# Down products of four batches side by side in TensorE's column tiles, in place of four chunks of one batch

## The edit

Batches are taken in groups of four. The down product of a whole group is made at once: each of the four column tiles holds one batch (its B twice over, 32 columns), and each tile adds up all 16 chunks of its batch in PSUM. So no partial sums have to be copied or added, and `total`, `spread` and `keep_part` are gone. VectorE splits v of the four batches in one pass of five operations in place of four operations per batch; the row layout then needs each batch's terms at four places, and ScalarE copies them there (`place`, four copies of 32 x 128 per batch). The order of the terms of A in the stack changes to match. y is kept in eight slots in place of four, as a group's down product waits for the whole group and its up products come a group later. The order of mixes, down and up products, of additions and of loads and stores follows. The end has one down product for the last four batches, then their four up products.

```diff
-V_TERM = [1, 1, 1, 2, 2, 2, 3, 3]
-A_TERM = [1, 2, 3, 1, 2, 3, 1, 2]
+A_TERM = [1, 1, 2, 2, 3, 3, 1, 2]
...
-    LEAD = SLOTS + 2
+    GROUP = TILES
+    NG = N // GROUP
+    X_SLOTS = GROUP
+    Y_SLOTS = 2 * GROUP
+    Z_SLOTS = GROUP
...
-        b_sel = [sb(f"b_sel{s}", [P, CHUNKS * R]) for s in range(2)]
+        b_sel = [sb(f"b_sel{t}", [P, CHUNKS, 2, R]) for t in range(GROUP)]
...
+            def turn(i):
+
+                ahead, behind = GROUP * (i + 1), GROUP * (i - 1)
+                load(ahead, 0)
+                load(ahead + 1, 1)
+                store(behind, 0)
+                load(ahead + 2, 2)
+                store(behind + 1, 1)
+                load(ahead + 3, 3)
+                store(behind + 2, 2)
+                store(behind + 3, 3)
...
-            def down(b, k):
-
-                pe.wait_ge(y_kept, GROUPS * (b + 1))
-                pe.wait_ge(b_ready, b + 1)
-                wait(pe, v_step, 3 * b - 1)
-                for q in range(CHUNKS // TILES):
-                    for t in range(TILES):
-                        c = q * TILES + t
-                        last = nc.tensor.matmul(part_cols[Q * t:Q * t + R, :], b_sel[k % 2][:, c * R:(c + 1) * R],
-                                                y_sb[k][:, c * D:(c + 1) * D], start=(q == 0),
-                                                stop=(q == CHUNKS // TILES - 1), tile_position=(0, Q * t))
-                last.then_inc(part_made, 1)
-
-            def total(b):
-
-                pe.wait_ge(part_kept, b + 1)
-                nc.tensor.matmul(v_cols, spread[:, :, :].rearrange("p j r -> p (j r)"), part_sb[:, :],
-                                 start=True, stop=True).then_inc(v_made, 1)
+            def down(i, half):
+
+                pe.wait_ge(y_kept, BANKS * GROUP * (i + 1))
+                pe.wait_ge(b_ready, GROUP * (i + 1))
+                for c in range(CHUNKS):
+                    for t in range(GROUP):
+                        last = nc.tensor.matmul(
+                            v_cols[Q * t:Q * t + Q, :], b_sel[t][:, c, :, :].rearrange("p o r -> p (o r)"),
+                            y_sb[GROUP * half + t][:, c * D:(c + 1) * D], start=(c == 0), stop=(c == CHUNKS - 1),
+                            tile_position=(0, Q * t))
+                last.then_inc(down_made, 1)
...
-            def step(b, k, landed):
-
-
-                mix(b, k, 0, landed)
-                down(b - 1, (k - 1) % SLOTS)
-                up(b - 2, (k - 2) % SLOTS)
-                mix(b, k, 1)
-                total(b - 1)
-                mix(b, k, 2)
-                mix(b, k, 3)
-
+            def group(i, half):
+
+                b, behind, landed, s = i * GROUP, (i - 1) * GROUP, i * 16 + 16, GROUP * half
+                mix(b, s, 0, landed)
+                mix(b, s, 1)
+                down(i - 1, 1 - half)
+                mix(b, s, 2)
+                mix(b, s, 3)
+                mix(b + 1, s + 1, 0, landed)
+                mix(b + 1, s + 1, 1)
+                up(behind, 0)
+                mix(b + 1, s + 1, 2)
+                mix(b + 1, s + 1, 3)
+                mix(b + 2, s + 2, 0, landed)
+                up(behind + 1, 1)
...
+                up(behind + 2, 2)
...
+                up(behind + 3, 3)
+                mix(b + 3, s + 3, 3)
...
-            with pe.Fori(1, BODIES) as i:
-                for k in range(SLOTS):
-                    step(i * SLOTS + k, k, i * 16 + 16)
-            up_by_bank(N - 2, SLOTS - 2)
-            down(N - 1, SLOTS - 1)
-            total(N - 1)
-            up_by_bank(N - 1, SLOTS - 1)
+            group(1, 1)
+            with pe.Fori(1, NG // 2) as p:
+                group(p * 2, 0)
+                group(p * 2 + 1, 1)
+            down(NG - 1, 1)
+            up(N - 4, 0)
+            up(N - 3, 1)
+            up_by_bank(N - 2, 2)
+            up_by_bank(N - 1, 3)
...
+            def place(i, t, last):
+
+                if last:
+                    act.wait_ge(v33_made, i + 1)
+                    nc.scalar.copy(v_terms[t][3 * Q:, :], v_33[Q * t:Q * t + Q, :]).then_inc(v_placed, 1)
+                else:
+                    act.wait_ge(v12_made, i + 1)
+                    for q in range(3):
+                        nc.scalar.copy(v_terms[t][Q * q:Q * q + Q, :], v_12[Q * t:Q * t + Q, :])
...
+            def group(i, half):
+
+                b, s = i * GROUP, GROUP * half
+                keep(b, s, 0)
+                keep(b, s, 1)
+                keep(b, s, 2)
+                place(i - 1, 0, False)
+                place(i - 1, 0, True)
+                keep(b, s, 3)
+                for t in range(1, GROUP):
+                    keep(b + 1, s + 1, t - 1)
+                    place(i - 1, t, False)
+                    place(i - 1, t, True)
+                keep(b + 1, s + 1, 3)
...
+            def split_v(i):
+
+                dve.wait_ge(down_made, i + 1)
+                wait(dve, v_placed, GROUP * i)
+                nc.vector.tensor_copy(v_first[:, :], v_cols).then_inc(v1_made, 1)
+                dve.wait_ge(v1_made, i + 1)
+                nc.vector.scalar_tensor_tensor(out=v_12[:, :], in0=v_first[:, :], scalar=minus_odd[:, 0:1],
+                                               in1=v_cols, op0=ALU.mult, op1=ALU.add).then_inc(v12_made, 1)
+                nc.vector.tensor_tensor(v_rest[:, :], v_cols, v_first[:, :], ALU.subtract).then_inc(rest_split, 1)
+                dve.wait_ge(rest_split, i + 1)
+                nc.vector.tensor_copy(v_second[:, :], v_rest[:, :]).then_inc(v2_made, 1)
+                dve.wait_ge(v2_made, i + 1)
+                nc.vector.tensor_tensor(v_33[:, :], v_rest[:, :], v_second[:, :], ALU.subtract
+                                        ).then_inc(v33_made, 1)
...
+            def group(i, half):
+
+                split_v(i)
+                for k in range(GROUP):
+                    finish(i * GROUP + k, GROUP * half + k, i * 16)
+                    pick_a(i * GROUP + k + 2, k % 2)
```

More of the change, by code:

```diff
@@ L59, in cond_mix_adapter_kernel @@
     PARTS = 2
-    bank_of = [n % Y_BANKS for n in range(SLOTS * GROUPS)]
-    bank_of[-1] = 1
+    bank_of = [n % Y_BANKS for n in range(Y_SLOTS * BANKS)]
     def bank_user_before(n):
@@ L70, in bank_user_before, with finished_before @@
         return n - m
-    def banks_before(b):
-        return WHOLE + (b - WHOLE) * GROUPS
+    def finished_before(b):
+        return WHOLE + (b - WHOLE) * BANKS
     def wait(engine, sem, value):
@@ L86, in sem @@
             return ctx.enter_context(nc.semaphore(name))
-        x_sb = [sb(f"x_sb{s}", [C, T]) for s in range(SLOTS)]
-        y_sb = [sb(f"y_sb{s}", [P, CHUNKS * D]) for s in range(SLOTS)]
+        x_sb = [sb(f"x_sb{s}", [C, T]) for s in range(X_SLOTS)]
+        y_all = sb("y_all", [P, Y_SLOTS * T])
+        y_sb = [y_all[:, s * T:(s + 1) * T] for s in range(Y_SLOTS)]
         cond_sb = sb("cond_sb", [1, N], I32)
@@ L113, in cond_mix_adapter_kernel @@
         v_second = sb("v_second", [P, D], BF16)
-        v_terms = [sb(f"v_terms{s}", [P, D], BF16) for s in range(2)]
+        v_12 = sb("v_12", [P, D], BF16)
+        v_33 = sb("v_33", [P, D], BF16)
+        v_terms = [sb(f"v_terms{t}", [P, D], BF16) for t in range(GROUP)]
         y_ps = [ctx.enter_context(nc.psum_tensor(f"y_ps{i}", [P, BANK], F32)) for i in range(Y_BANKS)]
@@ L149, in cond_mix_adapter_kernel @@
         a_ready = sem("a_ready")
-        a_ready_act = sem("a_ready_act")
         y_made = sem("y_made")
         y_kept = sem("y_kept")
[L153 to L157, removed]
+        down_made = sem("down_made")
+        v1_made = sem("v1_made")
+        v12_made = sem("v12_made")
+        rest_split = sem("rest_split")
+        v2_made = sem("v2_made")
+        v33_made = sem("v33_made")
+        v_placed = sem("v_placed")
         up_made = sem("up_made")
@@ L197, in _ @@
             load_a(1)
-            sp.dma_start(b_all[:, :], down_b.rearrange("p a k r -> p (a k r)")).then_inc(b_loaded, 16)
-            for b in range(2, SLOTS):
+            for b in range(2, GROUP):
                 load_w(b)
                 load(b, b)
+            sp.dma_start(b_all[:, :], down_b.rearrange("p a k r -> p (a k r)")).then_inc(b_loaded, 16)
             sp.dma_start(w_all[:, :], mix_w.rearrange("c s d -> c (s d)")).then_inc(w_loaded, 16)
-            for b in range(SLOTS, LEAD):
-                load(b, b % SLOTS)
-            with sp.Fori(0, BODIES - 2) as i:
-                for k in range(SLOTS):
[L207 to L213, removed]
+            for k in range(GROUP):
+                load(GROUP + k, k)
+            with sp.Fori(0, (NG - 2) // 2) as p:
+                for h in range(2):
+                    turn(p * 2 + 1 + h)
+            for k in range(GROUP):
+                store(GROUP * (NG - 2) + k, k)
+            for b in range(GROUP * (NG - 1), WHOLE):
+                store(b, b % GROUP)
             for b in range(WHOLE, N):
-                for g in range(GROUPS):
```

(197 more changed lines are left out.)

91 lines of the change are left out of this document (34 added, 57 removed).

## The program it belongs to

```python
def _L0_cond_ref(x, condition, weights):      # x 64x128x2048, weights 16x128x128
    W = weights[condition]
    return jnp.einsum('bct,bcd->bdt', x, W)

def _L1_cond_ref(x, A, B, adapter_ids):       # A 8x2048x16, B 8x16x2048
    B_sel = B[adapter_ids]
    A_sel = A[adapter_ids]
    Bx = jnp.einsum('bni,bri->bnr', x, B_sel)
    out = jnp.einsum('bnr,bor->bno', Bx, A_sel)
    return out * SCALING                      # SCALING = 1

x = x + _L0_cond_ref(x, itok_B_0_15, L0_cond_weights)
x = x + _L1_cond_ref(x, L1_cond_A, L1_cond_B, itok_B_3_7)
return x
```

## The kernel as it stood

| | before |
|---|---|
| measured time, median of 3 (lowest to highest) | 406.24 us (406.03 to 406.30) |
| span of the profiled execution | 404.4 us |
| TensorE matmul busy | 386.0 us (95%) |
| VectorE busy | 300.0 us (74%) |
| ScalarE busy | 163.2 us (40%) |
| GpSimd busy | 63.3 us (16%) |
| moved by DMA | 137.77 MB, mean 341 GB/s; the main queue's packets 94.3% of 16 engines' span |
| mean granted TensorE clock | 0.996 of 2.4 GHz |
| chain that ended last | PE mix (L297) 55%, down (L310) 15%, up (L322) 15%, total (L318) 4% |

### One profiled run, no edit

How to read it: one execution, slowest core, us unless ns; L and a number is a source line. 1 busy time by engine, 2 the same in 40 slices (tenths; PEclk the granted TensorE clock), 3 DMA queues, 4 the chain that set the end, 5 groups by cost and what they waited for, 6 DMA issues and landing times.

```text
span 404.4 us, 14375 instructions
## 1 busy us (share of the span) xinstructions
PE 386.0 (95%) x5376; PEld 363.3 (90%) x5376; DVE 300.0 (74%) x478; ACT 163.2 (40%) x269; POOL 63.3 (16%) x150
## 2 busy tenths in 40 slices
PE   3899989999999999999999999999999999999992
PEld 3798889999999999999999999999999999999982
DVE  0977777787778777877786777778777877777785
ACT  1675333344334334433443343344334433443440
POOL 1711111111111111111111111111111111111100
PEclk9999999999999999999999999999999999999998
DMA  6984899999999999999999999999999999999837
GB/s 213 421 335 178 307 310 293 370 363 357 370 361 350 340 387 353 348 372 360 361 369 349 355 360 351 362 357 370 378 356 333 350 369 370 359 331 390 356 156 260
DMA packets 20607, 137.77 MB, mean 341 GB/s; under 512 B 2292, under 2 KB 2804, under 8 KB 4340
## 3 DMA queue, kind: packets, MB, share of 16 engines
q1 hardware_dynamic: 20596, 137.64, 94.3%
HBM read 70.52 MB, written 67.11 MB: 340 GB/s over the span
## 4 chain that ended last, share of the span: by engine, by line
PE 89%; DVE 3%; POOL 2%; DMA 2%; issue 1%; SPq 1%; ACT 0%; DVEq 0%; POOLq 0%
PE y_ps L297 55%; PE v_ps L310 15%; PE up_ps L322 15%; PE v_ps L318 4%; DMA w_first<-in_mix_w 1%; POOL spread L266 1%; DVE a_terms L521 1%; PE up_ps L351 1%; DVE a_terms L579 1%; ACT a_stack L433 0%; DVE a_sel L516 0%; DMA cond_sb<-in_condition 0%; SPq L176 0%; DVE v_rest L502 0%; POOLq L233 0%
## 5 line engine op out<-in xcount | busy, mean ns | idle before, releaser
L297 PE MATMUL y_ps<-w_sel,x_sb 128*128 128x128 f32 x2048 | 256.2, 279 | 6.4 <-POOL w_sel L241 6.3
L297 PEld LDWEIGHTS y_ps<-w_sel,x_sb 128*128 128x128 f32 x2048 | 241.6, 194 | 7.2 <-issue 7.0
L422 ACT COPY y_sb<-y_ps 128x512 f32<-128x512 f32 x256 | 150.3, 587 | 222.8 <-PE y_ps L297 222.7
L521 DVE TENSOR_TENSOR a_terms<-y_sb,up_ps 128x2048 f32<-128x2048 f32 x62 | 141.9, 2289 | 50.1 <-PE up_ps L322 50.1
L322 PEld LDWEIGHTS up_ps<-v_terms,a_sel 128*128 128x128 bf16 x1024 | 57.5, 98 | 16.3 <-issue 13.6
L322 PE MATMUL up_ps<-v_terms,a_sel 128*128 128x128 bf16 x1024 | 68.3, 220 | 3.2 <-DVE v_terms L508 2.3
L310 PE MATMUL v_ps<-y_sb,b_sel 128*16 128x128 f32 x2048 | 68.5, 274 | 1.4 <-issue 1.2
L229 POOL TENSOR_TENSOR w_sel<-w_all,ident 128x128 f32<-128x128 f32 x60 | 27.5, 458 | 208.1 <-PE y_ps L297 207.8
L310 PEld LDWEIGHTS v_ps<-y_sb,b_sel 128*16 128x16 f32 x2048 | 50.3, 96 | 9.4 <-issue 1.8
L516 DVE COPY a_sel<-a_stack 128x2048 bf16 x63 | 43.0, 683 | 0.6 <-ACT a_stack L433 0.6
L235 POOL COPY b_sel<-b_all 128x256 f32 x64 | 26.8, 419 | 102.1 <-PE v_ps L310 101.1
(11 more groups left out here) (29 smaller groups left out, 36.7 us busy)
## 6 DMA issues: line engine op xcount, KB each, us to landing
x_sb<-in_x SPq DMA_DIRECT2D x63, 1024.0 KB, 8.3
out_z<-a_terms SPq DMA_DIRECT2D x62, 1024.0 KB, 10.1
out_z<-a_terms SPq DMA_DIRECT2D x8, 256.0 KB, 3.0
a_all<-in_up_a SPq DMA_DIRECT2D x2, 512.0 KB, 7.0
b_all<-in_down_b SPq DMA_DIRECT2D x1, 1024.0 KB, 10.2
w_all<-in_mix_w SPq DMA_DIRECT2D x1, 1024.0 KB, 14.8
x_sb<-in_x SPq DMA_DIRECT2D x1, 768.0 KB, 4.2
w_first<-in_mix_w SPq DMA_DIRECT2D x4, 64.0 KB, 7.2
```

What stands on the lines that cost most here:

```text
L297: last = nc.tensor.matmul(y_ps[bank_of[n]][:, j * D:(j + 1) * D], x_sb[k][:, c * P:(c + 1) * P], w_sel[k % 2][:, :], start=True, stop=True)
L422: nc.scalar.copy(y_sb[k][:, g * BANK:(g + 1) * BANK], y_ps[bank_of[k * GROUPS + g]][:, :]).then_inc(y_kept, 1)
L521: nc.vector.tensor_tensor(z_sb[k], y_sb[k][:, :], up_ps[:, :], ALU.add).then_inc(z_done, 1)
```

## Timing with the edit

Change in run time: -1.3%.

The kernel with the change takes 399.91 us (median of four runs, 399.55 to 401.71), where the kernel before took 406.13 us on the same chip: a ratio of 0.9865, 95% interval 0.9834 to 0.9896, or 6.2 us less. Its profiled span is 397.9 us, where that of before was 404.4 us.

A forecast was written before the change was run, and what follows sets the result against it. The prediction took TensorE to set the pace, with the DMA queues (share 1.00 at 360 GB/s) a close second limit. It summed 406.2 - 14 - 4 - 5 + 10 + about 1 to a stated 392 us, range 384 to 402.

The forecast's parts named there:

- The totals stand on the path, 0.22 us each: On TensorE in the loop, the change removes 63 total products of 0.22 us each from the path: 14 us.
- Down work keeps its time, four batches in four times one batch: In the loop, four batches' down side by side takes four times the present 1.0 us, once per group.
- the sum: Whole kernel: 406.2 - 14 - 4 - 5 + 10 + about 1, written as 392 us.
- Gaps around the per-batch waits give 3 to 5 us: In the loop, gaps around the per-batch waits may give 3 to 5 us more; the sum takes 4.
- Placing copies of some 4.3 us per group hardly stall TensorE, with three banks: ScalarE gains sixteen copies per group, some 4.3 us, beside sixteen evictions of 0.59 us; hardly a stall expected.
- the 18 us forecast for totals and gaps: In the loop, the sum's 14 us for removed totals and 4 us for gaps around the per-batch waits.
- The end costs 10 us more, 22 us in all: After the last mix, down, split, placing, ups, additions and last store take about 22 us, against 11.8 before: 10 more.
- If the queues give only about 365 GB/s, some 7 us of waiting for x come back: Late in the kernel, TensorE would ask for 380 GB/s; queues giving about 365 bring back some 7 us of waiting.
- the strongest counter-case, that 360 GB/s is the limit: Steady groups keep 5.85 us per batch and only the longer end remains: about 411 us; chance of slower 0.10.
- a second limit close by: DMA queues over the loop: their share of 1.00 at 360 GB/s was taken as a limit close behind TensorE.
- the last 1 us: The final term of the whole-kernel sum, plus about 1 us, given without an explanation.
- the 5 us of down and up work that moves behind the last mix: Down and up work that stood ahead of the last mix and now follows it: 5 us, subtracted in the forecast.

## Review

### Why the prediction was wrong on the size

The direction was right, and the time lies in the range named, 384 to 402 us, but the gain was less than half of what was forecast: 6.2 us, where 392 from 406.2 us would have been 14. In the traces the 6.5 us of span are made up of three parts: the loop got 12.9 us shorter (from the first mix of the fifth batch to the end of the last mix, 353.4 to 340.5 us), the start 7.1 us shorter (that mix begins at 32.1 us, before at 39.2 us), and the end 13.6 us longer (25.35 us after the last mix, before 11.8 us). The fifth batch's mixes begin with the first of these rows before, and halfway in the second one after, whose first 16 records belong to the fourth batch:

```profile
39.18 1.11 PE L297 MATMUL y_ps<-w_sel,x_sb 128*128 128x128 f32 x8
...
30.27 3.79 PE L307 MATMUL y_ps<-w_sel,x_sb 128*128 128x128 f32 x32
```

**The main cause of the gain is that TensorE no longer makes the total of each batch: sixty such products put back cost 12.1 us. Two things hold the gain down to 6.2 us: the end, 13.6 us longer, of which 10 were forecast, and a wait for ScalarE in each group, which was put at hardly anything and cost 9.9 us, as the same kernel with the placing copies merely later in ScalarE's order took 390.0 us.** This last is the step that failed. That 390.0 lies so near the forecast of 392 is in part luck, since a cheaper down block (some 5.5 us) and a still longer end (3.6 us), neither of them forecast, work against each other.

- *The totals stand on the path, 0.22 us each: right.* With sixty spare products of this kind put back into the changed kernel, four for each group of four batches, a group took 23.49 us in place of 22.59, and the kernel 411.98 us in place of 399.91: 12.1 us, or 0.20 us for each.

- *Down work keeps its time, four batches in four times one batch: nearly right.* The block took 3.63 us in place of four times 1.00 us. The 0.37 us between them make some 5.5 us over the 15 groups of the loop, which the sum did not hold; where they come from was not tested. The profile's busy time of these records fell too (59.4 us, before 68.5 us); their mean of 273 ns is no price, since four tiles run side by side.

- *Gaps around the per-batch waits give 3 to 5 us: borne out, by difference.* Without the wait for ScalarE a group took 21.91 us, before 4 x 5.85 = 23.40 us: 1.49 us, of which 0.88 are four totals and 0.37 the down block. The 0.24 us left make 3.6 us over 15 groups.

- *Placing copies of some 4.3 us per group hardly stall TensorE, with three banks: this step failed.* The price was nearly right: a copy took 0.295 us, sixteen 4.7 us. What failed was to set them against the group's whole time, in which ScalarE has room (58% busy after the change). All sixteen stood among the first evictions after the down block, and there eight evictions (copies of a bank from PSUM to SBUF) and sixteen placing copies made 9.4 us of work in a row for ScalarE, while TensorE can make a bank of mixes every 0.9 us; the three banks were used up, and TensorE waited once in each of the 15 groups. With the copies of the third and fourth batch merely put later in ScalarE's order the wait was gone, a group took 21.91 us in place of 22.59 (15 times 0.68 us are 10.2 us), and the kernel 390.0 us: 9.9 us less. That is more than the 5.1 us by which the loop fell short of the 18 us forecast for totals and gaps; the cheaper down block hid the difference. The Trainium skill's page "VectorE: DVE Perf Modes", section "The TRN2 errata — SBUF-src ops pay a fixed extra latency per instruction", gives 350 cycles at 1.2 GHz for a ScalarE copy of 128 elements from SBUF, an estimated 292 ns; the trace agrees, with 295 ns for 32 partitions of 128 elements.

- *The end costs 10 us more, 22 us in all: the mechanism was right, the size off by 3.4 us.* It took 25.35 us. Not counted were the wait for the last eviction (0.7 us), the second up at a lower granted clock (1.88 us in place of 1.08: 0.8 us), 0.7 us more for the two batches by bank (5.7 us in place of 5), 1.2 us of the last store (5.2 us in place of 4) and some handovers. With the last group's down, split and placing left out the kernel took 394.04 us, so they cost 5.9 us, of which 0.8 are the second up, which then kept its clock. With all four batches added by bank it took 395.68 us, 4.2 us less; 2.0 of these lie in the additions that TensorE waits for and 1.2 in the last stores, which ended sooner, and 1.0 ahead of the end. So the draining stores alone do not set the end.

- *If the queues give only about 365 GB/s, some 7 us of waiting for x come back, and the strongest counter-case, that 360 GB/s is the limit: neither held.* The changed kernel moved 369 GB/s from 50 to 350 us, and the one with the placing later 382 GB/s, with no wait for a load. A DMA share of 1.00 at 360 GB/s was read as a second limit close by; but the share stayed where it was at higher rates (0.98 at 369, 0.99 at 382). With a load and a store of 1 MB every 5.65 us, each some 8.5 to 10.5 us on its way, more than three transfers were under way on average (an estimate: 19 us of travel in every 5.65), so a share near 1 tells little of what more could be moved. The Trainium skill's page "DMA: Bandwidth & Descriptors", section "Where 436 GB/s comes from", says that about 358 GB/s per core binds transfers between HBM and SBUF. By that, this change could have brought nothing in the loop, where 356 GB/s were moved before; the traces of this one core do not agree, with 382 GB/s of loads and stores together. The section "Bandwidth" of that page of the Trainium skill has 425 GB/s for a 16 MB load and gives about 358 GB/s for the case that both cores of an HBM domain stream; no run here shows either.

- *The sum.* Its terms, 406.2 - 14 - 4 - 5 + 10 + 1, make 394.2 us, and 392 was written; 2 us of the miss are this slip. What the last 1 us stands for was not said. The 18 us forecast for totals and gaps came out as 12.9 us in the loop, the 5 us of down and up work that moves behind the last mix as 7.1 us in the start, and the end as 13.6 us in place of 10.

What stays open: placing on VectorE does away with the wait for ScalarE too, but with the additions waiting behind sixteen copies in a row the kernel took 410.8 us; whether copies placed singly between VectorE's additions would serve as well as the later order on ScalarE was not tried. Nor was a shorter end tried together with the later order. Why the granted clock fell in the end's second up in the changed kernel, yet only later in the kernel without the last down, is not settled either.

### What to carry to other kernels

An engine that is half idle over the whole run can still stall the one that sets the pace: small copies that are added to it must be laid against the deadlines of its other work (here a PSUM bank every 0.9 us, and three banks) and spread up to the point where each is needed, which was worth 9.9 us here against 6.2 us for the whole change. Work that is gathered into groups moves to the end of the kernel what no longer has anything to hide behind, so count the end's chain piece by piece, handovers and last store with it. A busy share of the DMA engines near 1 does not show that the rate is at its limit: here it was 1.00 at 360 GB/s and 0.99 at 382, and what told was that nothing waited for a load.

### What the runs showed of the hardware that was not expected

- Copies of 32 x 128 bf16 took 295 ns on ScalarE, where the shortest and the longest of 192 are 292 and 298 ns, but anything from 182 to 653 ns on VectorE. Placed there, the 240 copies of the loop had a mean of 256 ns, but half of them took at most 187 ns; all 51 that took more than 250 ns ran while GpSimd was working, and of the 147 that met no GpSimd instruction the longest took 193 ns.
- Over 300 us of loads and stores together, one core's queue moved 382 GB/s, with 1 MB transfers and a DMA share of 0.99.
- In the end of the changed kernel the granted clock was 1.00 from 372.5 to 379 us, with TensorE busy 3.9 of 6.5 us, and still 1.00 in the first up (379.0 to 380.2). From 380.2 to 382.6 us, where TensorE was idle, its mean was 0.53, and in the second up (382.6 to 384.6) it was 0.50, the lower of its two levels, 1.2 GHz: 16 bf16 products took 1.88 us in place of 1.08.
